# Attention rows in an audio tower: the work of a row placed in other steps of its eight-step pipeline

### Which function is being tuned?

```python
h = _L0_tok_ref(x, W_ve, b_ve, W_lin, b_lin)      # differences, two running averages, 128 features
h = h + _L0_attn_ref(_layernorm(h), w_qkv, w_out, b_out)
h = h + _L0_ffn_ref(_layernorm(h), attn_w, attn_b, gate_w, gate_b, w1, b1, w2, b2)

# _L0_attn_ref
attn = einsum('bhqd,bhkd->bhqk', q, k) / sqrt(16)
bias = where(pos <= 0, pos * log(0.9), 0)          # pos = key - query
out = einsum('bhqk,bhkd->bqhd', softmax(attn + bias), v)
out = einsum('bsh,oh->bso', out, w_out) + b_out
# _L0_ffn_ref: scores = x @ attn_w, gates = softmax(pooled @ gate_w), the top 2 of 8 experts
```

### What does the change do?

The operations stay the same, and so do their sizes; their steps in the order of each engine change. On TensorE the router's products move from step 7 of iteration i for row i-2 to step 3 one iteration later (row i-3), and weighing, turning norm2 and turning the sums each move one step later. On VectorE the statistics, their aggregation, the remainder of queries and keys, one scan and others move to other steps, and the router's copy stands right after the maximum of step 3. On ScalarE the copy of the turned sums is the first after the exponential of step 6. The copies of the stacked queries and keys are issued in two parts with the maxima's rows between them. Two waits on `ps_o` follow its new order of users, and the pipeline gets one iteration more.

```diff
--- before.py
+++ after.py
@@ -135,7 +135,7 @@
 
 def run_pipeline(iteration):
 
-    for i in range(-3, B + 2):
+    for i in range(-3, B + 3):
         iteration(Row(0, 0).plus(i))
 
 
@@ -326,7 +326,7 @@
                 sp.dma_start(stacks[ROW_M:ROW_M + 2, row.slot, 0, :, :].rearrange("r h (t p) -> r (h t) p", t=NT),
                              mxt[:]).then_inc(s_mrow[row.slot], 16)
 
-            def stack(row):
+            def stack_high(row):
 
                 sp.wait_ge(s_qkh, row.count())
                 if not row.after(RING):
@@ -334,6 +334,7 @@
                 for which, to, part in ((0, 1, 1), (0, 2, 1), (1, 0, 2), (1, 1, 2)):
                     sp.dma_start(stacks[to * HD:(to + 1) * HD, row.slot, which, :, :],
                                  parts[:, part, :]).then_inc(s_stack[row.slot], 16)
+            def stack_low(row):
                 sp.wait_ge(s_qkl, row.count())
                 for which, to, part in ((0, 0, 0), (1, 2, 3)):
                     sp.dma_start(stacks[to * HD:(to + 1) * HD, row.slot, which, :, :],
@@ -388,9 +389,11 @@
             def iteration(i):
                 here, new, nxt, done = (i.plus(k) for k in (5, 3, 1, -2))
                 if new.exists:
-                    stack(new)
+                    stack_high(new)
                 if nxt.exists:
                     max_rows(nxt)
+                if new.exists:
+                    stack_low(new)
                 if begins_group(here) and here.group > 0:
                     normed_rows(here.group)
                 if done.exists:
@@ -594,30 +597,30 @@
                 act.copy(xt_all[:, row.index, 0, :], ps_qk[:, 0:T]).then_inc(s_x2h, 1)
 
             def iteration(i):
-                ahead, new, nxt, old, done = (i.plus(k) for k in (6, 3, 1, -1, -2))
+                ahead, here, new, nxt, old, done = (i.plus(k) for k in (6, 5, 3, 1, -1, -2))
                 for h in range(NH):
                     if i.exists:
                         exps(i, h)
                     if h == 0 and new.exists:
                         qk_hi(new)
+                    if h == 1 and begins_group(here) and here.group > 0:
+                        normed_high(here.group)
                     if h == 2 and old.exists:
                         o_out(old, 1)
                     if h == 2 and new.exists:
                         v_out(new)
                     if h == 3 and nxt.exists:
                         max_out(nxt)
-                    if h == 3 and done.exists:
+                    if h == 4 and done.exists:
                         normed(done)
-                    if h == 4 and done.exists:
+                    if h == 5 and begins_group(ahead) and ahead.group > 0:
+                        rstd_wide(ahead.group)
+                    if h == 6 and old.exists:
+                        o_turned_out(old)
+                    if h == 6 and i.exists:
+                        o_out(i, 0)
+                    if h == 6 and done.exists:
                         norm2_hi(done)
-                    if h == 4 and begins_group(ahead) and ahead.group > 0:
-                        rstd_wide(ahead.group)
-                    if h == 5 and old.exists:
-                        o_turned_out(old)
-                    if h == 5 and i.exists:
-                        o_out(i, 0)
-                    if h == 7 and begins_group(ahead) and ahead.group > 0:
-                        normed_high(ahead.group)
                     if h == 7 and old.exists:
                         h2_out(old)
 
@@ -783,7 +786,7 @@
                                 ps_o[0:P, 0:NT * (1 + E)]).then_inc(s_sgo, 1)
 
             def iteration(i):
-                scan, ahead, new, mid, nxt, old, done = (i.plus(k) for k in (7, 6, 3, 2, 1, -1, -2))
+                scan, ahead, new, mid, nxt, old, done, past = (i.plus(k) for k in (7, 6, 3, 2, 1, -1, -2, -3))
                 scans = begins_group(scan) and scan.group > 0
                 begins = begins_group(ahead) and ahead.group > 0
                 for h in range(NH):
@@ -792,34 +795,33 @@
                         score_max(row, g)
                     if h == 0 and nxt.exists:
                         max_parts(nxt)
-                    if h == 0 and done.exists:
+                    if h == 1 and begins:
+                        spread_terms(ahead.group)
+                    if h == 1 and done.exists:
                         dve.wait_ge(s_h2, done.count())
                         stats(done, lambda t: h_all[0:P, done.u, t * D:(t + 1) * D], st2, s_st2)
-                    if h == 0 and begins:
-                        spread_terms(ahead.group)
-                    if h == 1 and done.exists:
+                    if h == 2 and begins:
+                        variance_out(ahead.group)
+                    if h == 2 and done.exists:
                         dve.wait_ge(s_st2, done.count(NT))
                         aggregate(done, st2, mv2, ve2, s_ag2, s_ve2)
-                    if h == 1 and new.exists:
+                    if h == 2 and scans:
+                        ends(scan.group)
+                        average_forward(scan.group)
+                    if h == 3 and past.exists:
+                        router_out(past)
+                    if h == 3 and new.exists:
                         low(new, parts[:, 0:4:3, :], ps_qk[:, 0:2 * T].rearrange("p (a t) -> p a t", a=2),
                             parts[:, 1:3, :], s_qkh, s_qkl)
-                    if h == 1 and begins:
-                        variance_out(ahead.group)
-                    if h == 2 and scans:
-                        ends(scan.group)
-                    if h == 3 and scans:
-                        average_forward(scan.group)
                     if h == 4 and old.exists:
                         o_normed(old)
-                    if h == 4 and scans:
+                    if h == 5 and scans:
                         average_backward(scan.group)
-                    if h == 5 and done.exists:
+                    if h == 6 and done.exists:
                         low(done, xt_all[:, done.index, 1, :], ps_qk[:, 0:T], xt_all[:, done.index, 0, :],
                             s_x2h, s_x2l)
-                    if h == 6 and begins:
+                    if h == 7 and begins:
                         normed_inputs(ahead.group)
-                    if h == 7 and done.exists:
-                        router_out(done)
 
             run_pipeline(iteration)
 
@@ -945,10 +947,10 @@
                 pe.wait_ge(s_exp, row.count(NH, HG * (g + 1)))
                 if g == 0:
                     pe.wait_ge(s_vsb, row.count())
-                    if row.after(1):
+                    if row.after(3):
+                        pe.wait_ge(s_sgo, row.plus(-3).count())
+                    elif row.after(1):
                         pe.wait_ge(s_oev, row.plus(-1).count(2))
-                elif row.after(2):
-                    pe.wait_ge(s_sgo, row.plus(-2).count())
                 else:
                     pe.wait_ge(s_oev, row.count(2, 1))
                 for k in range(NT):
@@ -996,7 +998,7 @@
 
             def router(row):
                 if row.plus(2).exists:
-                    pe.wait_ge(s_oev, row.plus(2).count(2, 1))
+                    pe.wait_ge(s_oev, row.plus(2).count(2))
                 else:
                     pe.wait_ge(s_sgo, row.plus(-1).count())
                 pe.wait_ge(s_x2l, row.count())
@@ -1010,7 +1012,7 @@
                 last.then_inc(s_sg, 1)
 
             def iteration(i):
-                ahead, new, mid, nxt, old, done = (i.plus(k) for k in (6, 3, 2, 1, -1, -2))
+                ahead, new, mid, nxt, old, done, past = (i.plus(k) for k in (6, 3, 2, 1, -1, -2, -3))
                 begins = begins_group(ahead) and ahead.group > 0
                 for h in range(NH):
                     if i.exists:
@@ -1031,20 +1033,20 @@
                         values(new)
                     if h == 2 and nxt.exists:
                         turn_max(nxt)
+                    if h == 3 and past.exists:
+                        router(past)
                     if h == 4 and old.exists:
                         turn_to_tokens(old)
-                    if h == 4 and i.exists:
+                    if h == 5 and i.exists:
                         weigh(i, 0)
-                    if h == 4 and done.exists:
+                    if h == 5 and done.exists:
                         turn_norm2(done)
-                    if h == 5 and old.exists:
+                    if h == 6 and old.exists:
                         turn_o(old)
-                    if h == 5 and begins:
+                    if h == 6 and begins:
                         turn_rstd(ahead.group, nxt if nxt.exists else None)
                     if h == 7 and old.exists:
                         project(old)
-                    if h == 7 and done.exists:
-                        router(done)
 
             run_pipeline(iteration)
 
```

### What did one profiled run look like?

One profiled execution on the slowest core, in us unless ns is written; L12 is line 12 of the kernel. 1 busy time (PEld: TensorE's weight loads), 2 busy tenths in 40 slices (PEclk: granted clock), 3 DMA queues, 4 the chain that ended last, 5 costly groups with the idle time before them and its releaser, 6 DMA issues. The chain is left out here.

```text
span 1059.6 us, 28457 instructions
## 1 busy us (share of the span) xinstructions
PE 998.0 (94%) x9576; PEld 812.0 (77%) x9576; DVE 867.8 (82%) x1979; ACT 750.3 (71%) x1839; POOL 188.6 (18%) x324
## 2 busy tenths in 40 slices
PE   3799999999999999999999999689999999999997
PEld 2577777777777777777777777368888888888886
DVE  6788888888888888888888887268888888888886
ACT  2267777777777777877777777357777777777775
POOL 4232232232231241241242221100000000000000
PEclk8599999999999999999999999779999999999999
DMA  2312322322322322322322221101111111111111
GB/s 52 95 49 79 88 58 76 90 57 74 91 59 74 90 59 75 89 62 73 87 63 75 79 68 32 36 9 46 47 50 50 47 47 48 50 49 45 47 50 40
DMA packets 114996, 64.97 MB, mean 61 GB/s; under 512 B 74632, under 2 KB 113808, under 8 KB 114860
## 3 DMA queue, kind: packets, MB, share of 16 engines
q1 hardware_dynamic: 114140, 62.94, 21.9%
q10 hardware_dynamic: 720, 0.20, 0.1%
HBM read 15.36 MB, written 16.38 MB: 30 GB/s over the span
## 5 line engine op out<-in xcount | busy, mean ns | idle before, releaser
L745 DVE TENSOR_REDUCE mx<-ps_s 125x2 f32<-125x500 f32 x512 | 333.0, 672 | 84.3 <-PE ps_s L911 82.5
L571 ACT ACTIVATE pt<-ps_st 125x500 f32<-125x500 f32 x512 | 296.4, 596 | 90.2 <-PE ps_st L940 88.2
L1147 ACT ACTIVATE hid<-ps_h,b_sel 128x250 f32<-128x250 f32 x512 | 198.4, 470 | 60.7 <-PE ps_h L1287 60.2
L911 PE MATMUL ps_s<-stacks 96*125 96x250 bf16 x1024 | 200.8, 278 | 13.4 <-DVE mx L745 11.0
L935 PE MATMUL ps_st<-stacks 100*125 100x250 bf16 x1024 | 202.8, 280 | 1.1 <-ACT pt L571 0.4
L1287 PE MATMUL ps_h<-xt_all,ws 128*128 128x250 bf16 x1536 | 186.7, 271 | 0.0
L1297 PE MATMUL ps_e<-hid_h,ws 128*128 128x250 bf16 x1024 | 185.2, 270 | 0.3 <-DVE hid_l L1220 0.3
L1287 PEld LDWEIGHTS ps_h<-xt_all,ws 128*128 x1536 | 149.8, 98 | 16.0 <-issue 0.2
L1220 DVE TENSOR_TENSOR hid_l<-hid,hid_h 128x1000 bf16<-128x1000 f32 x128 | 153.7, 1201 | 4.4
L911 PEld LDWEIGHTS ps_s<-stacks 96*125 96x125 bf16 x1024 | 124.7, 140 | 31.3 <-DVE mx L745 29.6
L940 PE MATMUL ps_st<-bf_consts 125*125 125x250 bf16 x512 | 140.3, 274 | 0.0
(11 more groups left out here) (176 smaller groups left out, 1361.2 us busy)
## 6 DMA issues: line engine op xcount, KB each, us to landing
stacks<-parts SPq DMA_DIRECT2D x384, 62.5 KB, 2.6
h_rows<-h_all SPq DMA_DIRECT2D x64, 125.0 KB
h_ring<-h_rows SPq DMA_DIRECT2D x64, 125.0 KB
out_h<-out_sb SPq DMA_DIRECT2D x64, 125.0 KB
wf<-in_w SPq DMA_DIRECT2D x16, 256.0 KB, 3.4
xq_rows<-xq SPq DMA_DIRECT2D x48, 62.5 KB
xe_rows<-xe SPq DMA_DIRECT2D x48, 62.5 KB, 2.4
x_raw<-in_x SPq DMA_DIRECT2D x16, 125.0 KB, 3.4
```

Of the source, the lines that this page charges most:

```text
L571: act.activation(pt[0:P, h, :, :].rearrange("p a t -> p (a t)"), ps_st[h % 2][0:P, 0:NT * T], ACT.Exp, scale=LAMBDA).then_inc(s_exp, 1)
L745: dve.tensor_reduce(mx[0:P, h * NT:(h + 1) * NT], ps_s[h % 2][0:P, 0:NT * T].rearrange("p (a t) -> p a t", a=NT), AX_X, ALU.max).then_inc( ...
L911: last = pe.matmul(ps_s[h % 2][0:P, t * T:(t + 1) * T], head(0, row, h, ROWS_MAX, t * P, P), head(1, row, h, ROWS_MAX, 0, T), start=True, ...
L1147: last = act.activation(hid[:, k, c, :], ps_h[2 * k + half][:, j * T:(j + 1) * T], ACT.Gelu, bias=b1_sel[:, c, k, b:b + 1])
```

### What were the times without the change?

| | |
|---|---|
| median of 3 runs | 1061.63 us (1061.62 to 1061.88) |
| profiled execution, its own time | 1061.71 us |
| profiled span | 1059.6 us, mean granted TensorE clock 0.972 |
| PE busy | 998.0 us, 94% of the span |
| PEld (weight loads) busy | 812.0 us, 77% |
| DVE (VectorE) busy | 867.8 us, 82% |
| ACT (ScalarE) busy | 750.3 us, 71% |
| POOL (GpSimd) busy | 188.6 us, 18% |
| from 300 to 400 us, inside the attention phase | PE 96.59, PEld 76.55, DVE 85.32, ACT 76.20, POOL 33.19 us busy |

### What happened to the run time?

Slower: a run takes 2.2% more time than it did.

The changed kernel takes 1084.97 us (median; 1084.16 to 1086.13), the kernel before 1061.66 us in the same comparison: a ratio of 1.022, with a 95% interval of 1.0202 to 1.0238. It is 23.3 us slower. The prediction said 1058.5 us.

The account below looks back on a forecast made before the run. The prediction took TensorE to set the attention stage's pace, with only waits able to go; -0.5 - 0.5 + 0.4 and about +0.4 made -0.2 us per four rows, about -3 us over 16 groups: 1058.5 us, range 1046 to 1070.

Parts of the forecast that it names:

- TensorE sets the pace, and the waits for maxima are what can go: Attention stage: TensorE starts four rows 39.42 us apart; its waits for VectorE's maxima, 29.6 us over the stage, can shrink.
- The row behind the group row gains 0.5 us, the ordinary rows 0.1 to 0.3: Rows without group work: moved VectorE work and a halved TensorE step 4 save 0.5 us, then 0.1 to 0.3 each.
- The turned sums' copy comes 0.2 us late for the projection in three rows of four: Step 6, rows without group work: the copy ends at 1.47 us, wanted at about 1.3, an estimated 0.2 us wait each.
- The wait for the variance grows by 0.4 us: Group row, before the maxima are turned: the 0.40 us wait grows by an estimated 0.4, the copy standing behind a maximum.
- Four rows end 0.2 us shorter: Attention stage, four rows: gains and added waits sum to -0.2 us, times 16 groups about -3 us.
- The sum counts each wait by its length: Attention stage, four rows: waits removed and added are entered in us: -0.5 - 0.5 + 0.4 and about +0.4.
- the other side: Step 6: norm2's remainder just ahead of the waiting query/key product costs 0.6 us more per group, ending at 1068; slower 0.34.
- The extra round carries only the last router: End of the pipeline: the added round holds only the last router, and the experts' stage is untouched; no cost was given.

### Why the change made the kernel slower, and why the prediction missed it

**The main cause.** The change puts two instructions of VectorE later in every fourth row: the spread terms behind the maximum of step 1, the copy-out of the variance behind the maximum of step 2. Putting back the copy-out alone takes the changed kernel from 1084.97 to 1052.06 us, putting back both to 1046.10; the same two moves made in the kernel before take it from 1061.6 to 1085.94 us. The two moves cost 24.3 us in the kernel before and 38.9 us in the changed one. Of the 38.9, 19.4 us are time at half the clock, 17.4 are longer group rows at full clock (11.34 us against 10.10, 14 times), and 1.3 come ahead of the first of them. The other moves together gain 15.5 us.

**How one late instruction stops TensorE.** TensorE can't turn the row's maxima before VectorE has copied the variance out of the same PSUM bank. In the changed kernel that copy stands behind a maximum whose scores TensorE issues only after the variance products. The timeline shows the chain:

```profile
315.21 0.60 PE L853 MATMUL ps_in<-own,y_q 128*125 128x4 f32 x4 [0.30 <-DVE y_q L661]
...
316.02 0.38 PE L913 MATMUL ps_s<-stacks 96*125 96x250 bf16 x2
...
316.44 0.68 DVE L748 TENSOR_REDUCE mx<-ps_s 125x2 f32<-125x500 f32 x1 [0.89 <-PE ps_s L913]
...
317.03 0.22 DVE L668 TENSOR_SCALAR ve<-ps_in,spread 125x8 f32<-125x8 f32 x1
...
317.40 0.21 PE L928 MATMUL ps_in<-bf_consts,mxp 125*32 125x125 bf16 x1 [0.88 <-DVE ve L668]
```

VectorE itself stands idle for 0.89 us in front of that maximum (L748), although the variance's products end at 315.81 and its copy-out (L668) could follow them, because the order of its stream lets nothing past. Before, the copy-out stood in the step ahead and TensorE waited 0.40 us.

**What the waits cost beyond their length.** In the 14 group rows TensorE waits 0.23 to 0.31 us before the variance products (0.43 in the first) and 0.88 us before the maxima are turned. At full clock such a row takes 11.34 us instead of the 10.76 of the kernel before, 0.58 us more, 8.1 us together. In 8 of the 14 the granted clock fell from 1.00 to 0.50 within 1.4 us behind the second wait, and those rows took 12.8 to 14.6 us instead of 11.34: 19.4 us more. With the waits kept and filled by products that nobody reads, the clock stayed at 1.00 and the kernel took 1065.65 us. So of the 23.3 us lost, 19.4 are time at half the clock; the waits' length adds 8.1; the rows behind the group rows give back 6 (9.48 against 9.86 us, 9.23 against 9.29); the end, behind the last group's rows, adds 2.1; and the start gives back 0.2. The Trainium skill, "TensorE: Matmul & The Clock Gate", section "What's actually happening", says that a monitor sets the array's clock by how busy it has lately been; the trace agrees, with 0.50 behind the waits and 1.00 with the same waits filled.

The steps of the prediction, one by one:

- *TensorE sets the pace, and the waits for maxima are what can go.* Right. They went from 29.6 to 9.3 us over the phase.
- *The row behind the group row gains 0.5 us, the ordinary rows 0.1 to 0.3.* Right in direction, too large in size: 0.38 us, then 0.06 and 0. In the first ordinary row a weight load's wait of 0.31 us for a maximum was exchanged for one of 0.20 for the turned sums, in the second one of 0.22 for one of 0.20.
- *The turned sums' copy comes 0.2 us late for the projection in three rows of four.* Right: with the longer waits of the last rows left out, 7.3 us in 36 waits from 110 to 600 us, 0.20 each. The sum had 0.4 us for this and the late scan together.
- *The wait for the variance grows by 0.4 us.* Nearly right: from 0.40 to 0.88. But the other wait, 0.23 to 0.31 us before the variance products, wasn't in the sum: the spread terms move too, behind a maximum.
- *Four rows end 0.2 us shorter.* Wrong even at full clock: 11.34 + 9.48 + 9.23 + 9.51 = 39.56 us against 39.42, so 0.14 longer, 2 us over 14 groups. (The sum was multiplied by 16; the trace has 14 such group rows.)
- *The sum counts each wait by its length.* This is the step that failed. All group rows of the kernel before ran at a clock of 1.00 with waits of 0.40 us, and the prediction took the clock as given. It looked for the other side in norm2's remainder ahead of the query/key product, at 1068 us; that product never waited for it (its only wait from 25 us on is one of 1.5 us at 28.7 us, for the query/key remainder of the row before). No term of the sum had room for the 19.4 us at half the clock; with the clock held at 1.00 the changed kernel took 1065.65 us.
- *The extra round carries only the last router.* It isn't free: from the end of the last group's rows (638.02 us, before 616.89) to the end of the span, the changed kernel takes 444.8 us instead of 442.7. In the last rows, where no scores are left to cover them, TensorE waits 0.40 us for the turned sums and 0.31 and 0.61 us for the sums that the router must follow; that these waits are all of the 2.1 us isn't shown.

**What stays open.** Why the clock fell in eight group rows and not in six with the same two waits. The length of the first wait doesn't decide it: the clock fell in three rows where it was 0.23 to 0.24 us, and held in two where it was 0.30. The time at which they come seems to: the fall begins anywhere from 0.15 to 1.36 us behind the second wait's end, and the eight falls begin at 71.3, 112.3, 153.3, 235.2, 358.1, 399.0, 480.9 and 603.8 us, each a whole multiple of about 41 us from the first, while four rows take 39.6 us where nothing fell and 41.0 to 42.8 where the clock did. So the falls seem to keep a time that isn't the kernel's. The Trainium skill, "TensorE: Matmul & The Clock Gate", section "What's actually happening", says that the monitor's window runs freely, not in step with the kernel. That fits these times, but no run here shifted the waits against it. Which of the two waits is needed isn't settled either: with 0.23 to 0.30 us left and the 0.88 gone the clock held, and the 0.88 alone wasn't tried.

### What carries over to other kernels?

When an instruction of a second engine is moved behind another, ask what that other one waits for: if it waits for work that the pacing engine issues only after the producer, the pacing engine stands still for the whole round trip. On a TensorE that is nearly full, price a new idle stretch twice, by its length and by the clock behind it, and compare the granted clock of the two traces before anything else. A rearrangement of many moves can hide one bad one: here all but two of them gained 15.5 us together, and the two lost 38.9.

### What did the runs show of the hardware that wasn't expected?

The clock can fall in a stage in which TensorE is busy 97% of the time: two idle stretches of 0.23 to 0.31 (once 0.43) and 0.88 us within 3 us were enough in 8 of 14 cases, while in the kernel before one of 0.64 us in the row behind the group row (TensorE waiting for a maximum at 317.63 us) never did it, at a clock of 1.00 from 100 to 600 us. Each fall cost 1.6 or 3.25 us of row time. 13 products of about 0.11 us in each group row, which do nothing for the result, gave back 19.3 us.
